# Another order of the seven products in the first stage of a feed-forward step, with the bank of product 2 copied and that of product 3 added

### What does this kernel compute?

```python
# x: (8, 2048, 1024) f32, hidden width 4096
x = x + attn_block(layernorm(x))
#   attn_block: linear attention (elu, normalised q and k), output product, layernorm, and then
h = gelu(attn_out @ W1 + b1)
out = layernorm(h @ W2 + b2 + attn_out)
# and a second network on z = layernorm(x):
h = bitlinear(z, w_fc) + gate * (z @ v.T @ fast_b.T @ u.T)
r = relu(h)
x = x + bitlinear(r * r, w_proj)     # bitlinear: ternary weights times a scale by row
```

### Which lines change?

The first stage issues product 0 of the next step ahead of product 3 (before: behind it), and product 6 ahead of product 5. VectorE now copies bank C with product 2 into gP and adds bank B with product 3 to it (before: copied B, then added C). The activation of g12 on ScalarE moves from the start of the next step into its own step, ahead of that of g21. On VectorE the first two sums of the finished step come ahead of the copy of product 1's bank, and the low half of g21 behind all four sums. The waits and the order of the weight loads follow. Left out here: the same reordering in the loads ahead of the stage, and the sync engine's waits for f_p[6] that become f_p[5].

```diff
@@ -26,7 +26,7 @@
 LEFT1 = (5, 0, 2, 4, 3, 1, 6)
 RIGHT1 = (0, 6, 2, 4, 3, 1, 5)
 RIGHT2 = (0, 6, 4, 2, 3, 1, 5)
-FIRST = (1, 2, 3, None, 4, 5, 6)
+FIRST = (1, 2, None, 3, 4, 6, 5)
 HSLOT = (1, 5, 2, 4, 3, 0, 6)
 
 
@@ -1529,9 +1529,9 @@
                         t.wait_ge(h_c, 2 * n - 2)
                     if i == 3:
                         t.wait_ge(h_u, 2 * n + 1)
+                    if i == 6:
+                        t.wait_ge(h_u, 2 * n + 2)
                     if i == 5:
-                        t.wait_ge(h_u, 2 * n + 2)
-                    if i == 6:
                         t.wait_ge(h_c, 2 * n + 1)
                     dst = bank((A, B, C, B, A, B, C)[i])
                     t.wait_ge(rg[s % RING], 16 * (s // RING + 1))
@@ -1557,7 +1557,7 @@
                 X = BANKS[qq % 2] + (6,)
                 Y = BANKS[1 - qq % 2] + (7,)
                 n2 = q * JQ + 2
-                t.wait_ge(h_g, 4 * n2 + 3)
+                t.wait_ge(h_g, 4 * n2 + 4)
                 t.wait_ge(h_c, 2 * n2 + 2)
                 if q == 0:
                     t.wait_ge(o_r, NT)
@@ -1655,8 +1655,8 @@
                 n = q * JQ + jj
                 sc.wait_ge(f_p[0], n + 1)
                 if jj >= 2:
-                    sc.wait_ge(h_g, 4 * n - 5)
-                    sc.wait_ge(h_u, 2 * n - 2)
+                    sc.wait_ge(h_g, 4 * n - 4)
+                    sc.wait_ge(h_c, 2 * n - 3)
                 elif q:
                     sc.wait_ge((c_21, c_12)[jj], NP * q)
                 else:
@@ -1683,8 +1683,6 @@
                 for jj in range(JQ + 1):
                     n, j = q * JQ + jj, qq * JQ + jj
                     if jj:
-                        sc.wait_ge(h_c, 2 * n)
-                        act(g12[(n - 1) % 2], g12[(n - 1) % 2], j - 1, F)
                         sc.wait_ge(h_sm, 2 * n - 1)
                         hi_part(jj - 1, SP1, 3, 2)
                     if jj == JQ:
@@ -1708,11 +1706,13 @@
                         sc.wait_ge(h_g, 4 * n + 2)
                         hi_part(jj, gP, 0, 2)
                         pull(wk, pulls(F, g, qq, "b"))
+                        pull(wk, pulls(F, g, qq, "c"))
+                        sc.wait_ge(h_c, 2 * n + 2)
+                        act(g12[n % 2], g12[n % 2], j, F)
                         sc.wait_ge(f_p[5], n + 1)
                         act(g21, bank(B), j + 16, F)
-                        sc.wait_ge(h_g, 4 * n + 3)
+                        sc.wait_ge(h_g, 4 * n + 4)
                         hi_part(jj, g21, 2, 1)
-                        pull(wk, pulls(F, g, qq, "c"))
                 pull(wk, pulls(F, g, qq, 0))
                 for w in range(1, 6):
                     pull(wk, pulls(F, g, qq, w))
@@ -1849,7 +1849,7 @@
             def sums(n, part):
 
                 if part == 0:
-                    v.wait_ge(h_g, 4 * n)
+                    v.wait_ge(h_g, 4 * n - 1)
                     if n > 1:
                         v.wait_ge(h_lo, 4 * n - 4)
                     g = g12[(n - 1) % 2]
@@ -1858,6 +1858,7 @@
                                     ).then_inc(h_sm, 1)
                 else:
                     v.wait_ge(h_sm, 2 * n - 1)
+                    v.wait_ge(h_g, 4 * n)
                     v.wait_ge(v_own.sem, v_own(v.tensor_tensor(
                         SP2[:, 0:512], SP1[:, 0:512], gP[:, 512:1024], ALU.subtract)))
                     v.tensor_tensor(SP2[:, 512:1024], g21, SP2[:, 0:512], ALU.subtract
@@ -1880,17 +1881,22 @@
                     n = q * JQ + jj
                     A, B, C = BANKS[(qq + jj) % 2]
                     if jj:
-                        v.wait_ge(h_hi, 4 * n - 2)
-                        lo_part(jj - 1, g21, 2, 1)
+                        sums(n, 0)
                     if jj < JQ:
                         v.wait_ge(f_p[1], n + 1)
                         if n > 1:
                             v.wait_ge(h_sm, 2 * n - 3)
                         v.tensor_copy(g12[n % 2], bank(B)).then_inc(h_u, 1)
                     if jj:
-                        sums(n, 0)
                         sums(n, 1)
+                        v.wait_ge(h_hi, 4 * n - 2)
+                        lo_part(jj - 1, g21, 2, 1)
                     if jj < JQ:
+                        v.wait_ge(f_p[2], n + 1)
+                        if n:
+                            v.wait_ge(h_sm, 2 * n)
+                            v.wait_ge(h_lo, 4 * n - 3)
+                        v.tensor_copy(gP[:, 0:512], bank(C)).then_inc(h_u, 1)
                         pull(wk, pulls(F, g, qq, "a"))
                     if jj:
                         v.wait_ge(h_hi, 4 * n - 1)
@@ -1899,12 +1905,8 @@
                         lo_part(jj - 1, SP2, 5, 2)
                     if jj < JQ:
                         v.wait_ge(f_p[3], n + 1)
-                        if n:
-                            v.wait_ge(h_lo, 4 * n)
-                        v.tensor_copy(gP[:, 0:512], bank(B)).then_inc(h_u, 1)
-                        v.wait_ge(f_p[2], n + 1)
                         v.wait_ge(h_u, 2 * n + 2)
-                        v.tensor_tensor(gP[:, 0:512], bank(C), gP[:, 0:512], ALU.add).then_inc(h_c, 1)
+                        v.tensor_tensor(gP[:, 0:512], bank(B), gP[:, 0:512], ALU.add).then_inc(h_c, 1)
                         pull(wk, pulls(F, g, qq, "b"))
                         v.wait_ge(h_hi, 4 * n + 1)
                         lo_part(jj, gP, 0, 2)
```

More of the change, by code:

```diff
@@ L637, in first_operands @@
                     for r, (j, k) in {0: ((0, (0, 0)),), 1: ((1, (0, 1)),), 2: ((2, (0, 2)),),
-                                      3: ((3, (0, 3)), (4, (1, 0)), (5, (0, 4)))}.get(i, ()):
+                                      3: ((3, (1, 0)), (4, (0, 3)), (5, (0, 4)))}.get(i, ()):
                         sy.dma_start(out=ring_[:, r * 1024:(r + 1) * 1024], in_=w1p_d[j, k]
@@ L1443, in ff_sync @@
                             if n >= NG * NQ * JQ + 2:
-                                sy.wait_ge(f_p[6], n - 1)
+                                sy.wait_ge(f_p[5], n - 1)
                             elif n == NG * NQ * JQ:
                                 sy.wait_ge(us_st, 32)
-                                sy.wait_ge(f_p[6], n)
+                                sy.wait_ge(f_p[5], n)
                             b = (n % 2) * 384
```

### What does the profiler show before the change?

The page is one execution under the profiler, slowest core; times in us unless marked ns, Lnnn a source line. Parts: engine busy times, 40 slices in busy tenths (PEclk is TensorE's granted clock), DMA queues, the critical chain, the costliest instruction groups (busy, mean ns, idle before and its releaser), DMA issues.

```text
span 3198.4 us, 44430 instructions; the slowest of 8 cores (3153.8 to 3198.4 us)
## 1 busy us (share of the span) xinstructions
PE 2823.7 (88%) x12753; PEld 1237.4 (39%) x12753; DVE 1946.9 (61%) x2680; ACT 1177.4 (37%) x1742; POOL 689.1 (22%) x1067
## 2 busy tenths in 40 slices
PE   5899979998998999877989799878798897899997
PEld 2444434443443434333434344323333343344443
DVE  5787655677666666553667575743767765445545
ACT  3344335553334343332415132322533532323422
POOL 2444301212232323111120211211022124100014
PEclk9999989999999999898999899988899898899999
DMA  7787628989876878698865756696344359422223
GB/s 202 220 236 220 194 80 273 287 264 213 252 245 208 251 223 239 159 206 225 211 197 150 191 164 188 187 194 170 120 147 154 122 169 187 124 69 75 74 67 127
DMA packets 428652, 582.25 MB, mean 182 GB/s; under 512 B 225360, under 2 KB 285048, under 8 KB 428414
## 3 DMA queue, kind: packets, MB, share of 16 engines
q1 hardware_dynamic: 348222, 306.73, 38.0%
q0 software_dynamic: 80192, 272.68, 27.7%
HBM read 360.63 MB, written 169.37 MB: 166 GB/s over the span
## 4 chain that ended last, share of the span: by engine, by line
PE 42%; DVE 15%; DMA 13%; SPq 10%; issue 9%; ACT 8%; POOL 1%; DVEq 1%; ACTq 0%; POOLq 0%
PE ps L1543 14%; PE ps L1593 13%; PE ps L1240 11%; SPq L621 7%; PE ps L1292 3%; DVE hq L1846 2%; DMA thr<-thr_d 2%; DMA fcp<-mkt 2%; ACT hq L1650 2%; DVE cac L1942 1%; DMA pjp<-mkt 1%; DMA quad<-w2q 1%; DVE quad L384 1%; DMA quad<-w1q 1%; DVE mkt L247 1%
## 5 line engine op out<-in xcount | busy, mean ns | idle before, releaser
L1543 PE MATMUL ps<-xo,ring 128*128 128x512 bf16 x4480 | 1050.5, 393 | 174.5 <-DVE g12b L1889 55.8
L1593 PE MATMUL ps<-ring,hq 128*128 128x512 bf16 x4416 | 987.5, 385 | 82.4 <-DMA ring<-w2p 49.0
L1543 PEld LDWEIGHTS ps<-xo,ring 128*128 128x128 bf16 x4480 | 445.1, 101 | 765.8 <-issue 288.3
L1593 PEld LDWEIGHTS ps<-ring,hq 128*128 128x128 bf16 x4416 | 432.8, 99 | 628.2 <-issue 135.4
L1942 DVE TENSOR_TENSOR cac<-ps,cac 128x512 f32<-128x512 f32 x336 | 209.5, 683 | 125.0 <-PE ps L1593 125.0
L384 DVE TENSOR_TENSOR quad<-quad,thr 128x512 f32<-128x512 f32 x128 | 87.9, 687 | 241.4 <-ACT quad L363 185.8
L362 ACT ACTIVATE mkt<-quad 128x512 bf16<-128x512 f32 x128 | 79.3, 619 | 303.4 <-DMA fcp<-mkt 138.2
L1650 ACT CAST hq<-SP 128x1024 bf16<-128x1024 f32 x128 | 134.1, 1047 | 132.0 <-DVE SP L1857 105.4
L1846 DVE TENSOR_TENSOR hq<-SP,hq 128x1024 bf16<-128x1024 f32 x128 | 154.8, 1221 | 42.3 <-ACT hq L1650 39.3
L284 ACT CAST mkt<-quad 128x512 bf16<-128x512 f32 x180 | 109.4, 615 | 177.5 <-DVE quad L474 60.6
L247 DVE TENSOR_TENSOR mkt<-quad,mkt 128x512 bf16<-128x512 f32 x180 | 123.3, 686 | 69.8 <-ACT mkt L284 68.9
(11 more groups left out here) (218 smaller groups left out, 3542.9 us busy)
## 6 DMA issues: line engine op xcount, KB each, us to landing
ring<-w1p SPq DMA_DIRECT2D x224, 256.0 KB, 3.8
ring<-w2p SPq DMA_DIRECT2D x224, 256.0 KB, 4.7
ring<-fcp SPq DMA_DIRECT2D x224, 128.0 KB, 2.3
ring<-pjp SPq DMA_DIRECT2D x112, 256.0 KB, 2.8
w1p<-mkt POOLq DMA_DIRECT2D x84, 256.0 KB, 4.7
w2p<-mkt POOLq DMA_DIRECT2D x84, 256.0 KB, 5.1
xop<-mkt POOLq DMA_DIRECT2D x84, 256.0 KB, 4.7
xs<-x SPq DMA_DIRECT2D x32, 512.0 KB, 7.9
```

The source lines that it names most:

```text
L1543: m = t.matmul(dst, w[:, wl * 512 + k * 128:wl * 512 + k * 128 + 128], xo[:, ((i * 2 + xl) * 4 + k) * 512:((i * 2 + xl) * 4 + k + 1) * 512 ...
L1593: m = t.matmul(bank(dst[p]), hq[:, hb:hb + 128], w[:, wl * 512:wl * 512 + 512], start=(i in (0, 4) and jj == 0 and pi == 0), stop=(jj == J ...
```

### How fast was the old version?

| | us |
|---|---|
| time, median of 3 runs (lowest to highest) | 3180.86 (3175.49 to 3351.61) |
| profiled execution, its time | 3199.9 |
| its span, slowest core (all cores) | 3198.4 (3153.8 to 3198.4) |
| TensorE matmul busy | 2823.7 (88%) |
| VectorE busy | 1946.9 (61%) |
| ScalarE busy | 1177.4 (37%) |
| first stage, matmuls L1543, busy | 1050.5 |
| second stage, matmuls L1593, busy | 987.5 |
| idle time of TensorE just before L1543 | 174.5 |

### Faster or slower?

Change in run time: +0.89%.

The changed kernel takes 3212.8 us (median of 20 runs) against 3185.0 us for the kernel before (20 runs): a ratio of 1.0089, with a 95% interval of 1.0065 to 1.0113. Forecast were 3150 us and a range of 3108 to 3190.

What follows compares the result with a forecast made beforehand. The prediction took TensorE's waits for VectorE to empty its banks, 98.4 us (55.8, 12.3 and 30.3), as the ceiling of the gain and counted about a third as won: 3180.9 - 31 = 3150 us, range 3108 to 3190.

Steps and rivals of the forecast that it cites:

- two products cover the copy of product 1's bank instead of one: First stage: the next step's product 0 ahead of product 3 adds cover, 1.9 us in the second network.
- the stall that the prediction worked with: Long TensorE stall, second network: copy would end near 2281.2 instead of 2278.7, 2.5 us later, against 1.9 us of new cover.
- where VectorE is on time, the stalls of 1 to 2.5 us should vanish: TensorE's waits in steps where VectorE is not late by other work: these stalls, 1 to 2.5 us each, should go.
- The way to the other side: VectorE idles about 1 us more ahead of the sums in each of 64 steps; little is won, time ends at 3215 us.
- The gain of the rest, put at 31 us: TensorE's waits for VectorE's copies: about a third of the 98.4 us counted as won, some 31 us.

### Why was the prediction wrong?

- **Main cause.** The change put two sums on VectorE, which need ScalarE's activation of the step before, ahead of the copy of product 1's bank that TensorE waits for. With only the copy put back ahead of the sums, the changed kernel took 0.9993 of the time of the kernel before (3176.5 us), in place of 1.0089. With only the sums moved ahead in the old kernel it took 1.0189. VectorE's idle time ahead of the first sum went from 27.6 to 97.3 us a core.
- **The first step that failed: two products cover the copy of product 1's bank instead of one.** This was counted for every step. It does not hold in the last step of each quarter, which has no next product 0: there one product covers the copy as before, and the copy comes 3.60 us behind VectorE's addition of product 6's bank where it was 1.48 (1.20 in the stall that the prediction worked with, itself in a last step). That stall grew from 5.45 to 7.07 us; the prediction had its delay about right, 2.5 us against 2.4, and set 1.9 us of cover against it that this step does not have. Of the 25.7 us by which the first stages grew, 23.3 lie behind product 2 of these last steps, 17.6 of them in the first network. With the copy put back ahead of the sums this part fell from 241.4 to 210.1 us (218.1 before the change). That the missing cover is the reason is argued from the order of the products; no kernel changed the last step alone.
- **The second step that failed: where VectorE is on time, the stalls of 1 to 2.5 us should vanish.** It took TensorE for the engine that sets the step there. In the second network's second group, without other work, the step was 15.06 us before the change, and seven products take about 13.3 us. What set it was a loop through both engines: VectorE adds into gP (the buffer of products 2 and 3), ScalarE activates both halves and makes the high half, VectorE makes the low half and adds product 6's bank, ScalarE activates that sum, VectorE makes the sums, low halves and the addition into gP again. In this loop TensorE's waits are slack, and cover at one gate moves them to another: moving product 0 alone lowered the waits for the copy of product 1's bank from 70.5 to 55.9 us and raised those for the copy of product 3's bank from 29.3 to 54.2, at 1.0049 of the time. The change put one more copy into the loop, and the step became 15.48 us; over the 12 gaps between that group's steps this is about 4 us (182.2 to 186.2, medians of the eight cores), of the 5.6 by which its first stages grew.
- **That the loop sets the step there** is shown by the changed kernel with the addition of product 6's bank ahead of the low half of gP: the same operations, a step of 13.38 us, 0.9864 of the time before.
- **What was right.** In the long stall the copy does come about 2.5 us later. The waits for the copy into gP did vanish, from 29.3 us to none, but those for the copy of product 1's bank grew by 41.6. The way to the other side that the prediction named, about 1 us of new idle time on VectorE in each of 64 steps and 3215 us, fits what came, 1.1 us and 3212.8 us. Its number is luck in part: it was not added up from the rows, 64 times 1.1 us is 70 us, and a step of the loop grew by 0.42 us only. It also named steps that VectorE bounds, where VectorE was busy 60% of the span and the loop set the step, and it lay outside the range given.
- **The gain of the rest, put at 31 us,** is there in the first stages when the sums stay behind the copy: they are 27.2 us shorter a core than before the change. The second stages take 10.6 us of it back, with TensorE's waits for ScalarE's copies there going from 12.2 to 25.7 us, and the slowest core's time does not move (0.9993). Why these copies come later relative to TensorE was not tried.

**The clock took part.** In a last step of the changed kernel a wait of 4.07 us was followed by matmuls at the lower clock. The view by stretches of its slowest core (us, busy by engine, PEclk, DMA share, GB/s), ahead of that wait and behind it:

```profile
2908.00:2910.00 2.00, 2.00 (x10) 0.78 (x8) 1.48 (x2) 0.42 (x1) 0.00 (x0) 1.00 0.27 70
2914.20:2915.20 1.00, 1.00 (x3) 0.41 (x4) 0.90 (x2) 0.63 (x1) 0.00 (x0) 0.50 0.00 0
2915.20:2917.00 1.80, 1.80 (x6) 0.60 (x4) 1.80 (x4) 1.04 (x1) 0.00 (x0) 0.50 0.00 0
```

The granted clock is 1.00 (2.4 GHz) ahead of the wait and 0.50 (1.2 GHz) behind it. The same place in the kernel before, from the timeline:

```profile
2906.01 3.61 PE L1543 MATMUL ps<-xo,ring 128*128 128x512 bf16 x16 [0.97 <-DVE g12b L1889]
...
2912.39 2.49 PE L1543 MATMUL ps<-xo,ring 128*128 128x512 bf16 x8 [2.54 <-DVE gP L1904]
```

Sixteen matmuls behind a wait of 0.97 us took 3.61 us, and behind the 4.07 us of the changed kernel 4.98. But the kernel before pays in this place too: behind its wait of 2.54 us eight matmuls took 2.49 us, and the eight behind them 2.80, where eight at the full clock take 1.89. So this place alone shows no added cost of the clock. Over the kernel it shows: the first stage's matmuls, the same in number, are busy 1046.0 us a core before and 1057.5 after, 9.1 of these 11.5 us in the last steps behind product 2. Those that start over 0.35 us behind the one before without a wait, where 0.22 is the distance at the full clock, went from 265 to 315 a core. The idle time before them all grew by 15.7. So some 11 us of the first stages' growth are matmul time at the lower clock and not waiting. The Trainium skill, page "TensorE: Matmul & The Clock Gate", Part 1, describes a gate that passes half of the clock's pulses or all of them, by how busy the array has been; these rows show both levels.

### What carries over to other kernels?

When the engine that seems to be the bottleneck waits a little at several gates in each step, compare the step's length with the sum of its work. If it is longer, look for the closed loop through the other engines and count what the change adds to that loop, before counting cover at one gate. Count the cover for the last turn of a loop by itself: here it lacked the product that covered the copy in the others, and 23.3 of 25.7 us lay there. In an engine's program put what another engine waits for ahead of what itself has to wait: here one 0.7 us copy behind a wait of 1.7 us cost 0.9%, and the changed kernel with one addition moved ahead of a low half that waits for ScalarE took 1.4% less than the kernel before. The Trainium skill, page "Perfetto Trace Analysis", Optimization Strategies, advises to optimize the engines that block the critical path when the matmul engine idles; the kernel with that addition moved agrees, with 0.9864 of the time, and it needed no faster operation, only another order.

### What did the runs show that was not expected?

- Half-speed matmuls behind a single wait, and not by its length alone: the granted clock was 1.00 ahead of a wait of 4.07 us and 0.50 behind it; behind a wait of 1.92 us in the same quarter sixteen matmuls took 3.61 us, as at the full clock; and in the kernel with product 0 alone moved, eight matmuls behind a wait of 1.94 us took 3.42 us, where eight at the full clock take 1.89.
- The same sums moved ahead of the copy cost 1.9% (1.0112 to 1.0266, four runs) in the old order of products and 0.9% (1.0065 to 1.0113) as part of the whole change; the two intervals just touch. In the old order the first stages grew by 36.4 us ahead of product 3 of the last step and not behind product 2 of it (218.1 to 216.4); in the new one by 2.5 us and 23.3.
- VectorE's busy share hardly tells of this: 61% before, 60% after, and 62% in the fastest kernel of the study.
